# The product of the softmax probabilities with V in native fp32, in place of split fp32r products

### What is the reference?

```python
q = _rope(hidden_states @ _dequant(q_codes, q_scales))
k = _rope(hidden_states @ _dequant(k_codes, k_scales))
v = hidden_states @ _dequant(v_codes, v_scales)
...
scores = jnp.einsum('bhqd,bhkd->bhqk', q, k) * scale + mask[None, None]
attn = jax.nn.softmax(scores, axis=-1)
out = jnp.einsum('bhqk,bhkd->bhqd', attn, v)
return out @ _dequant(o_codes, o_scales)
```

### What does the change do?

V and the transposed probabilities are copied from PSUM to SBUF as plain fp32, and their product is one native fp32 matmul in place of three fp32r ones. The subtractions on VectorE that made the low parts of V (128x256) and of the probabilities (three of 128x512) go, and who waited for them now waits for ScalarE's copies. The first mixture layer gets buffers of its own, `fx0_hi` and `fx0_lo`.

```diff
-        pT_hi = sb("pT_hi", [P, 3, 512], F32R)
-        pT_lo = sb("pT_lo", [P, 3, 512], F32R)
+        pT = sb("pT", [P, 3, 512])
+        fx0_hi = sb("fx0_hi", [P, 2 * D], F32R)
+        fx0_lo = sb("fx0_lo", [P, 2 * D], F32R)
...
-        v_hi = sb("v_hi", [P, HALVES, HD], F32R)
-        v_lo = sb("v_lo", [P, HALVES, HD], F32R)
+        v = sb("v", [P, HALVES, HD])
...
@@ def scores(i, t):
-                    need(pe, ptl_done[0], i)
+                    need(pe, pth_done[0], i)
...
-                need(pe, ptl_done[1], i)
-                need(pe, ptl_done[2], i)
+                need(pe, pth_done[1], i)
+                need(pe, pth_done[2], i)
...
@@ def project_kv(j, slot):
-                need(pe, vl_done, j)
+                need(pe, vh_done, j)
...
@@ def values(i, t):
-                pe.wait_ge(vl_done, n)
+                pe.wait_ge(vh_done, n)
                 need(pe, acc_done[t], i)
                 for kc in range(t + 1):
                     k = (0 if t == 0 else 1 + kc)
-                    pe.wait_ge(ptl_done[k], n)
-                    mm = split_product(y_ps[t][:, :], (v_hi[:, kc, :], v_lo[:, kc, :]),
-                                       (pT_hi[:, k, :], pT_lo[:, k, :]), kc == 0, kc == t)
+                    pe.wait_ge(pth_done[k], n)
+                    mm = pe.matmul(y_ps[t][:, :], v[:, kc, :], pT[:, k, :], start=kc == 0, stop=kc == t)
...
@@ ScalarE, def item
-                split_hi(v_hi[:, :, :], kv_ps[:, :].rearrange("p (t k) -> p t k", t=HALVES)[:, :, P:S], vh_done)
+                split_hi(v[:, :, :], kv_ps[:, :].rearrange("p (t k) -> p t k", t=HALVES)[:, :, P:S], vh_done)
...
-                    split_hi(pT_hi[:, k, :], s_ps[:, k * 512:(k + 1) * 512], pth_done[k])
+                    split_hi(pT[:, k, :], s_ps[:, k * 512:(k + 1) * 512], pth_done[k])
...
@@ VectorE, def item
-                dve.wait_ge(vh_done, n)
-                split_lo(v_lo[:, :, :], kv_ps[:, :].rearrange("p (t k) -> p t k", t=HALVES)[:, :, P:S],
-                         v_hi[:, :, :], vl_done)
...
-                for k in range(3):
-                    dve.wait_ge(pth_done[k], n)
-                    split_lo(pT_lo[:, k, :], s_ps[:, k * 512:(k + 1) * 512], pT_hi[:, k, :], ptl_done[k])
```

More of the change, by code:

```diff
@@ L127, in build @@
         hg = rope_c[:, :, :].rearrange("p t n -> p (t n)")[:, 0:2 * ER]
-        fx_hi = [pT_hi[:, 0:2, :].rearrange("p t n -> p (t n)"), xs_hi[:, :, :].rearrange("p c t -> p (c t)")]
-        fx_lo = [pT_lo[:, 0:2, :].rearrange("p t n -> p (t n)"), xs_lo[:, :, :].rearrange("p c t -> p (c t)")]
+        fx_hi = [fx0_hi[:, :], xs_hi[:, :, :].rearrange("p c t -> p (c t)")]
+        fx_lo = [fx0_lo[:, :], xs_lo[:, :, :].rearrange("p c t -> p (c t)")]
         hT_hi, hT_lo = oT_hi[0:KC, 0, :], oT_lo[0:KC, 0, :]
@@ L177, in build @@
         mulk_done = sem("mulk_done")
-        vl_done = sem("vl_done")
-        ptl_done = [sem(f"ptl{k}_done") for k in range(3)]
         qtl_done, ktl_done = sem("qtl_done"), sem("ktl_done")
```

### What did one profiled run look like?

How to read it: one execution, slowest core, us unless ns; L and a number is a source line. 1 busy time by engine, 2 the same in 40 slices (tenths; PEclk the granted TensorE clock), 3 DMA queues, 4 the chain that set the end, 5 groups by cost and what they waited for, 6 DMA issues and landing times.

```text
span 1527.7 us, 30089 instructions
## 1 busy us (share of the span) xinstructions
PE 1500.7 (98%) x10112; PEld 1378.8 (90%) x10112; DVE 1316.0 (86%) x2661; ACT 699.8 (46%) x1894; POOL 487.6 (32%) x331
## 2 busy tenths in 40 slices
PE   6998999999999999999999999999999999999998
PEld 5888899999999999999999999999999999998887
DVE  6767999999999999999999999999999988889564
ACT  5664444444444444444444444444444444445441
POOL 0112333333333333333333333333333333332000
PEclk9999999999999999999999999999999999999999
DMA  6111111110011111111001111111110000000011
GB/s 238 52 47 40 35 34 34 35 34 20 32 35 34 34 34 34 34 34 34 29 22 34 34 34 34 34 34 34 34 34 20 32 18 17 17 9 1 14 45 52
DMA packets 25765, 55.81 MB, mean 37 GB/s; under 512 B 2704, under 2 KB 3472, under 8 KB 25744
## 3 DMA queue, kind: packets, MB, share of 16 engines
q1 hardware_dynamic: 25744, 55.53, 11.0%
HBM read 51.33 MB, written 4.19 MB: 36 GB/s over the span
## 4 chain that ended last, share of the span: by engine, by line
PE 96%; DVE 2%; ACT 1%; DMA 0%; issue 0%; POOL 0%; ACTq 0%
PE ps L287 28%; PE ps L288 28%; PE ps L289 28%; PE ps L460 4%; PE ps L389 4%; PE ps L453 2%; PE ps L295 1%; PE ps L446 1%; PE ps L342 0%; DVE pT_lo L730 0%; DVE bn L692 0%; DVE qT_lo L730 0%; DMA x<-x_in 0%; DVE rope_s L889 0%; DVE x L812 0%; DVE scales L737 0%
## 5 line engine op out<-in xcount | busy, mean ns | idle before, releaser
L1019 POOL TENSOR_TENSOR rope_c<-rope_c,rope_s 128x512 f32<-128x512 f32 x128 | 164.5, 1285 | 478.3 <-DVE rope_s L889 478.3
L287 PE MATMUL ps<-xs_hi,w_hi 128*128 128x256 f32 x1024 | 290.3, 284 | 0.0
L288 PE MATMUL ps<-xs_hi,w_lo 128*128 128x256 f32 x1024 | 290.3, 284 | 0.0
L289 PE MATMUL ps<-xs_lo,w_hi 128*128 128x256 f32 x1024 | 290.3, 283 | 0.0
L646 ACT ACTIVATE probs<-ps,nmax 128x128 f32<-128x128 f32 (+1 forms) x512 | 208.5, 424 | 73.4 <-DVE nmax L916 73.2
L287 PE MATMUL ps<-w_hi,oT_hi 128*128 (+2 forms) x576 | 233.8, 406 | 0.9 <-DVE oT_lo L730 0.9
L288 PE MATMUL ps<-w_hi,oT_lo 128*128 (+2 forms) x576 | 226.0, 392 | 0.0
L289 PE MATMUL ps<-w_lo,oT_hi 128*128 (+2 forms) x576 | 225.6, 392 | 0.0
L529 ACT ACTIVATE xs_hi<-xT 128x1024 fp32r (+1 forms) x64 | 68.1, 1064 | 302.1 <-PE ps L289 302.1
L287 PEld LDWEIGHTS ps<-xs_hi,w_hi 128*128 128x128 f32 x1024 | 197.3, 193 | 0.0
L288 PEld LDWEIGHTS ps<-xs_hi,w_lo 128*128 128x128 f32 x1024 | 197.2, 193 | 0.0
(11 more groups left out here) (101 smaller groups left out, 3375.9 us busy)
## 6 DMA issues: line engine op xcount, KB each, us to landing
codes<-w_codes SPq DMA_DIRECT2D x64, 320.0 KB
scales<-w_scales SPq DMA_DIRECT2D x64, 320.0 KB
out<-x SPq DMA_DIRECT2D x8, 512.0 KB, 2.8
x<-x_in SPq DMA_DIRECT2D x1, 2560.0 KB, 13.6
xT<-f_weights SPq DMA_DIRECT2D x7, 320.0 KB, 6.3
codes<-f_weights SPq DMA_DIRECT2D x7, 320.0 KB
x<-x_in SPq DMA_DIRECT2D x3, 512.0 KB, 4.9
cosq<-cos_q SPq DMA_DIRECT2D x1, 128.0 KB, 13.0
```

The costliest lines, as they stand in the source:

```text
L287: pe.matmul(ps, a_hi, b_hi, start=first, stop=False, skip_group_check=True)
L288: pe.matmul(ps, a_lo, b_hi, start=False, stop=False, skip_group_check=True)
L289: return pe.matmul(ps, a_hi, b_lo, start=False, stop=last, skip_group_check=True)
L1019: pool.tensor_tensor(q, q, rope_s[:, 2 * b:2 * b + 2, :], ALU.add).then_inc(rope_done[b], 1)
```

### What were the times without the change?

| what | value |
| --- | --- |
| time, median of 3 (lowest to highest) | 1528.92 us (1528.78 to 1530.38) |
| span of the profiled execution | 1527.7 us |
| TensorE busy | 1500.7 us (98%) |
| VectorE busy | 1316.0 us (86%) |
| ScalarE busy | 699.8 us (46%) |
| GpSimd busy | 487.6 us (32%) |
| mean granted TensorE clock | 0.996 of full speed |

### Did it help?

The edit cost 2.2% of the run time.

The kernel became slower: 1563.14 us, median of 4 runs (1561.32 to 1564.34), against 1529.06 us before (median of 4); the ratio is 1.022, 95% interval 1.0206 to 1.0235, so 34.1 us more. The profiled execution spans 1559.4 us, against 1527.7 before, so 31.7 us more. It is the shortest of the four: the others span 1560.2, 1561.8 and 1562.0 us, the last two with a mean granted clock of 0.995 where the profiled one has 0.997.

A forecast was written before the change was run, and what follows sets the result against it. The prediction took TensorE to bound the kernel: 1528.9 us, plus 35 for the native products, minus 2 for VectorE's relief, made 1562 us, 8 times in 10 between 1554 and 1568 us.

The forecast's parts named there:

- TensorE bounds the loop, so the change is priced by TensorE: Whole kernel: TensorE, 96% of the chain that ended last, sets the price; VectorE's relief counts only where TensorE waited.
- The price of a native column, read from another shape: First scores' native matmuls, 0.22 us per 128 columns, scaled to 0.87 us per 512-column product, 2.6 us an item.
- The other side: Product with V: 128-column record's 0.11 us is a weight-load floor; an item's products cost 1.37 us, about 1483 us; one in eight.
- 2 us given back by VectorE's relief: TensorE's waits in two places, 4.0 us in total: 2 us given back, as the next wait takes the rest.
- the term for the products: Product with V: three native matmuls for nine fp32r, 2.6 against 2.06 us an item, +35 us over 64 items.

### Why was the prediction right, and where its terms missed?

**TensorE bounds the loop, so the change is priced by TensorE.** Held. TensorE was 96% of the chain that ended last before the change and 97% after, and the span of the profiled execution grew by 31.7 us while TensorE's busy time grew by 32.6. Between 200 and 400 us, 600 and 800, and 1000 and 1200, TensorE was busy all of the time in both kernels; within the attention it waited in the first items and the last alone.

**The main cause.** A native fp32 product of 128x128 by 128x512 holds TensorE for 0.86 us; the three fp32r products that it replaces held it for 3 x 0.229 = 0.69 us. With three such products an item that is 0.51 us, and 33 us over 64 items, where the kernel went from 1529.1 to 1563.1 us, by 34; the turn of the loop grew from 20.05 to 20.59 us. It is shown in isolation: with only the products made native, and VectorE still making every low part, the kernel took 1562.6 us and its turn 20.59 us.

**The price of a native column, read from another shape.** The kernel before had native products of 128 columns only, 0.22 us each, and the forecast scaled them to 0.87 us for 512 columns; 0.86 was measured, so 2.57 us an item where 2.6 was forecast. The mechanism held, but the 0.87 does not follow from the rows: four products of 128 columns took 0.89 us there, which is the price of 512 columns. With 0.89 an item would have lost 0.61 us and the sum would have been 1566 us, still inside the range. Cutting each product into two of 256 columns left the time at 1563.3 us; a native matmul stands in the trace as two records, and one of 256 columns took 0.216 us against 0.43 for one of 512: the time follows the columns, with next to nothing fixed. The Trainium skill, "FP8 and Floating Point Precision", section TensorE Precision Notes, says that true fp32 takes four passes through the array; and "TensorE: Matmul & The Clock Gate", section "Wait — 56ns, not 53.3ns?", gives 215.7 ns for one matmul of 512 columns at the full clock. An estimate from the two pages together is four of those, 0.863 us, and the trace agrees with 0.86.

**The other side did not come.** The forecast gave one chance in eight to a faster kernel: had the 0.11 us of a 128-column record been the floor of a weight load, a 512-column record would have gone at the fp32r pace of 0.229 us and the kernel would have ended at about 1483 us. It goes at 0.43 us.

**The step that missed: 2 us given back by VectorE's relief.** The forecast took half of a wait row of 4.0 us for the low parts of the probabilities. 2.4 us of it was not theirs: the first mixture layer kept its own low parts in the same buffer, and that wait is still there. The rest, 1.6 us, stood once in the first items, and its place was taken by the wait for the rotated queries, which grew from 2.6 to 4.6 us. With split products as before and only the low parts left out, the kernel took 1531.0 us, ratio 1.0008 (0.9999 to 1.0018): VectorE did 148 us less and the time did not fall. With native products, too, it made no gain: 1562.6 us with VectorE's subtractions and 1563.1 without. The term is 0, not -2 us. With it the sum would have been 1564; but the term for the products was forecast as +35 us, and the 0.51 us measured for an item make 33. So the two terms missed by some 2 us each, in opposite directions, and that 1562 came within 1.1 us of the measured 1563.1 is in part luck.

### What carries over to other kernels?

On the engine that bounds the kernel, price a product by the time that its columns take in its type, not by the number of instructions: one native fp32 matmul in place of three fp32r ones is a third of the instructions and 1.25 times the time here (0.86 against 0.69 us). Work taken off an engine that the bounding one does not wait for was worth nothing here, even 136 us of it. And a wait row goes by the name of a buffer: ask in which stage it stands, and what else that stage waits for, before giving it back.

### What did the runs show of the hardware beyond that?

**A fp32r matmul is dearer than half a native record.** 512 columns took 0.229 us as fp32r, and a native record of 512 columns 0.43 us; a native product has two such records. So three fp32r matmuls against one native are 0.69 against 0.86 us, 1.25 times, where half a record for each (0.215) would have made it 1.33.

**VectorE and GpSimd lengthen each other when both work from SBUF.** With VectorE's subtractions gone its later work starts earlier and meets other work of GpSimd. The timeline of VectorE and GpSimd in one item, before:

```profile
815.12 2.42 POOL L1013 TENSOR_TENSOR xs_lo<-xT,xs_hi 128x1024 fp32r<-128x1024 f32 x1
816.67 1.55 DVE L737 SCALAR_TENSOR_TENSOR scales<-codes,scales  x1
819.13 0.68 DVE L730 TENSOR_TENSOR qT_lo<-rope_c,qT_hi 128x512 fp32r<-128x512 f32 x1
819.44 1.80 POOL L1003 TENSOR_TENSOR w_lo<-scales,w_hi  x1 [1.90 <-ACT w_hi L529]
```

and after:

```profile
831.70 1.17 DVE L734 SCALAR_TENSOR_TENSOR scales<-codes,scales  x1
832.15 2.99 POOL L1004 TENSOR_TENSOR xs_lo<-xT,xs_hi 128x1024 fp32r<-128x1024 f32 x1
835.09 1.55 POOL L994 TENSOR_TENSOR w_lo<-scales,w_hi  x1
836.18 1.01 DVE L727 TENSOR_TENSOR qT_lo<-rope_c,qT_hi 128x512 fp32r<-128x512 f32 x1
```

In both pairs the one that starts second is the long one, and it is so over all items: when their order turned round, the median of `scales` fell from 1.55 to 1.17 us and that of `xs_lo` rose from 2.42 to 2.99; `w_lo` fell from 1.80 to 1.55 and `qT_lo` rose from 0.68 to 1.01. The Trainium skill, "SBUF — State Buffer", section "SBUF: two separate sides", says that of a VectorE instruction with two inputs in SBUF and a GpSimd instruction that reads SBUF, the one that starts first has a shared pair of ports for its whole length and the other is fully blocked. The trace agrees in who is lengthened, but not in how much: the second would then be longer by the whole overlap, which was 0.87, 0.37, 0.72 and 0.46 us in the order of the rows, and it was longer by 0.38, 0.25, 0.57 and 0.33 us. None of it reached the end, as TensorE did not wait there.

**The clock in the last item.** Before the change TensorE stands still for part of the last item (2.23 of 4.00 us busy) and then shows a granted clock of 0.72 over four microseconds. The windows of the kernel before (us, busy time of each engine, granted clock, DMA):

```profile
1407.00:1411.00 4.00, 2.23 (x13) 1.99 (x14) 3.12 (x15) 3.56 (x9) 0.00 (x0) 0.85 0.02 4
1411.00:1415.00 4.00, 4.00 (x15) 3.21 (x15) 1.94 (x5) 2.00 (x3) 0.00 (x0) 0.72 0.00 0
```

and of the kernel after, same stage:

```profile
1437.00:1441.00 4.00, 3.40 (x17) 2.33 (x15) 2.88 (x7) 2.83 (x15) 0.00 (x0) 1.00 0.00 0
1441.00:1445.00 4.00, 2.59 (x16) 2.29 (x17) 2.82 (x12) 3.86 (x7) 0.00 (x0) 1.00 0.03 6
```

At 0.72 TensorE was part of the time at 1.2 GHz: from 1411.31 us on, fp32r matmuls of 512 columns follow each other by 0.43 us, and from 1413.35 us on by 0.23 again. The profile with split products and no low parts has the drop too (0.59 over 1411 to 1415 us). The two other native profiles do not, though TensorE is as idle there (2.19 and 1.99 us busy over 1441 to 1445 us). From the last record of the first scores to the end it is 126.8 us before (1400.9 to 1527.7), 126.7 with split products and no low parts, and 125.8 in all three native kernels. So about 1 us of the loss was given back there. That the clock is the reason goes by these five profiles alone and was not tried apart, nor was why the clock holds. It need not hold in every execution either: two further ones of the changed kernel had a mean granted clock of 0.995, where its profiled one had 0.997.
